# A fused four-layer graph kernel: the last layer's first counts, its feature groups and the first degree sums in another order

**Profile.** The page is one execution under the profiler, slowest core; times in us unless marked ns, Lnnn a source line. Parts: engine busy times, 40 slices in busy tenths (PEclk is TensorE's granted clock), DMA queues, the critical chain, the costliest instruction groups (busy, mean ns, idle before and its releaser), DMA issues.

```text
span 1109.5 us, 42005 instructions
## 1 busy us (share of the span) xinstructions
PE 1060.6 (96%) x16560; PEld 685.2 (62%) x16560; DVE 884.8 (80%) x1494; ACT 653.1 (59%) x1614; POOL 60.4 (5%) x138
## 2 busy tenths in 40 slices
PE   7889999999999978999999999999899999999996
PEld 6565666666666656666666666666555565655654
DVE  4989999999999975477887878787777667667675
ACT  2776778787878743323232332323267778778785
POOL 2000000000000001101010110101011000000000
PEclk9999999999999999999999999999999999999998
DMA  9999999999999606788989898998470495444301
GB/s 273 351 335 318 358 361 361 363 362 362 363 361 366 232 26 192 251 284 258 313 272 309 275 309 281 286 290 277 95 144 1 95 222 114 95 95 95 71 0 24
DMA packets 266954, 261.84 MB, mean 236 GB/s; under 512 B 26220, under 2 KB 266900, under 8 KB 266900
## 3 DMA queue, kind: packets, MB, share of 16 engines
q1 hardware_dynamic: 265936, 260.97, 77.4%
q10 hardware_dynamic: 964, 0.15, 0.1%
HBM read 232.25 MB, written 27.53 MB: 234 GB/s over the span
## 4 chain that ended last, share of the span: by engine, by line
PE 90%; ACT 4%; DVE 3%; issue 2%; ACTq 0%; POOL 0%; DVEq 0%; POOLq 0%
PE ps L498 31%; PE ps L540 25%; PE ps L720 8%; PE ps L751 7%; PE ps L753 7%; PE ps L553 7%; PE ps L491 1%; ACT at L983 1%; PE ps L524 1%; ACT work L839 1%; PE ps L477 1%; PE ps L727 1%; PE ps L664 1%; PE ps L689 0%; ACT ez L794 0%
## 5 line engine op out<-in xcount | busy, mean ns | idle before, releaser
L1079 DVE STREAM_TRANSPOSE at<-nat 128x1024 f32<-128x1024 f32 x380 | 436.8, 1209 | 44.8 <-PE ps L553 42.2
L498 PE MATMUL ps<-nat,ez 128*64 128x256 f32 x3200 | 357.9, 382 | 3.6 <-issue 2.9
L540 PE MATMUL ps<-at,xT 32*64 32x512 f32 x3840 | 336.4, 596 | 1.3 <-issue 1.3
L540 PE MATMUL ps<-at,tv 32*64 32x512 f32 x1280 | 325.0, 596 | 0.0
L498 PEld LDWEIGHTS ps<-nat,ez 128*64 128x64 f32 x3200 | 230.2, 137 | 117.8 <-issue 10.0
L983 ACT ACTIVATE at<-ps 128x512 int16<-128x512 f32 (+1 forms) x480 | 218.1, 528 | 64.5 <-PE ps L753 64.2
L1390 DVE CAST wr<-at 128x512 fp32r<-128x512 bf16 (+1 forms) x480 | 171.0, 387 | 82.3 <-ACT at L983 60.5
L839 ACT ACTIVATE work<-at 128x1280 bf16<-128x1280 f32 x154 | 193.3, 1256 | 0.5
L828 ACT ACTIVATE xT<-tv 32x128 f32<-32x128 f32 x480 | 147.5, 307 | 38.6 <-DVE tv L1242 31.4
L553 PEld LDWEIGHTS ps<-at,xT 32*64 32x64 f32 x3840 | 122.4, 131 | 58.8 <-issue 55.9
L540 PEld LDWEIGHTS ps<-at,xT 32*64 32x64 f32 x3840 | 117.6, 131 | 40.3 <-issue 40.0
(11 more groups left out here) (145 smaller groups left out, 651.8 us busy)
## 6 DMA issues: line engine op xcount, KB each, us to landing
nat<-in_adj SPq DMA_DIRECT2D x390, 512.0 KB, 7.1
mask_t<-hT SPq DMA_DIRECT2D x80, 320.0 KB, 6.9
nat<-mask_t SPq DMA_DIRECT2D x64, 320.0 KB, 6.9
at<-mask_t SPq DMA_DIRECT2D x16, 320.0 KB, 10.2
xa<-in_x SPq DMA_DIRECT2D x5, 256.0 KB, 4.8
ez<-xb SPq DMA_DIRECT2D x16, 80.0 KB, 2.2
out_x<-xa SPq DMA_DIRECT2D x16, 80.0 KB, 2.0
W<-in_L_gnn_W_u ACTq DMA_DIRECT2D x2, 16.0 KB, 3.8
```

What stands on the lines that cost most here:

```text
L498: return mm(tacc[h * F:(h + 1) * F, 0:PW], ez[:, k, :], nat[:, k, :], start=opens, stop=(k >= K - 2), skip_group_check=True)
L540: last = mm(hacc[h * F:(h + 1) * F, q * BANK:(q + 1) * BANK], x_of_quadrant(par_, q, x, j), cols[:, h, :, :], start=(first and c == 0), st ...
L1079: V.transpose(quad[par_][:, :, GK * grp:GK * (grp + 1), :].rearrange("p c k a -> p k c a"), nat[:, GK * grp:GK * (grp + 1), :].rearrange(" ...
```

**Timings so far.**

| | us |
|---|---|
| median of 3 runs (1109.35 to 1112.74) | 1110.22 |
| the profiled execution, its time | 1111.18 |
| the profiled execution, its span | 1109.5 |
| TensorE busy (PE) | 1060.6 (96%) |
| VectorE busy (DVE) | 884.8 (80%) |
| ScalarE busy (ACT) | 653.1 (59%) |
| GpSimd busy (POOL) | 60.4 (5%) |
| chain that ended last: PE, ACT, DVE, issue | 90%, 4%, 3%, 2% |
| L983, the bits from the counts, mean of one (ACT) | 0.528 |
| L839, a degree sum, mean of one of its two instructions (ACT), busy in all | 1.256, 193.3 |

**Task.**

```python
x = layernorm(x + L0(x, adj))   # h = adj @ (adj.T @ e), e = x plus a scaled x @ W per node kind; norm of h
x = layernorm(x + L1(x, adj))   # deg = adj.sum(axis=0) + 1; dinv = deg ** -0.5
                                # relu(dinv * (adj.T @ z + z) + b), z = dinv * (x @ W1)
x = layernorm(x + L2(x, adj))   # Ax = adj @ x; 1 - 0.1 * x - 0.01 * sum(x * Ax, axis=1)
x = layernorm(x + L3(x, adj))   # below

def L3(input, adj, weight, bias):
    support = input @ weight                 # "the W3 product"
    mask = (adj != 0)
    rank = cumsum(mask, axis=1)
    deg = rank[:, -1:]
    k = minimum(deg, 100.0)
    pos = rank - (deg - k)
    w = mask * where(pos > 0, 0.5 ** (k - pos), 0.0)
    return w @ support + bias
```

**Patch.**

1. The last two of the three banks for the counts are exchanged in part: part 1 is counted in `tacc`, part 2 in a main bank that is read out late. The counts of step 0 start directly behind the last product of the second pass, and the transposes of the first feature group stand between the counts of parts 1 and 2. The first group's turn in the last adds comes one block earlier.
2. VectorE does the first stages of the second feature group behind the first casts and the first low half. For that group VectorE makes the subtraction that GpSimd made before.
3. The stages from the product to the copy of the turned features come one step earlier against the steps of the row group; the turn, the W3 product, and the high and low half stay at their steps, so that the W3 product comes a step behind the copy.
4. Of the eight degree sums of the first panel, ScalarE makes five in their place, and three behind the second panel's `clear_tacc`.

```diff
--- before.py
+++ after.py
@@ -66,6 +66,7 @@
     CW = [BANK, BANK, RW - 2 * BANK]
     NC = len(CW)
     RB = RW // P
+    EARLY_DEG = 5
     LATE_DEG = 2
     assert N == NB * 2 * BANK and NP % 2 == 0 and NP >= 6 and 2 * F == P and RB * Q == K
 
@@ -223,7 +224,7 @@
 
         NVARS0, NVARS1 = NB + 1, NB
 
-        cnt = [hacc[:, 4 * BANK:5 * BANK], hacc[:, 3 * BANK:4 * BANK], tacc[:, 0:CW[2]]]
+        cnt = [hacc[:, 4 * BANK:5 * BANK], tacc, hacc[:, 3 * BANK:3 * BANK + CW[2]]]
         acc = [hacc[:, 2 * BANK:3 * BANK], hacc[:, BANK:2 * BANK], hacc[:, 0:CW[2]]]
 
         FSTEPS, FROOT = 5, 2
@@ -232,9 +233,9 @@
         F0 = [0, 4, 8]
         SLOT = [0, 4, 0]
 
-        LEAD = 11
+        LEAD = 12
         (T_TURN, T_PRODUCT, T_OUTER, T_CENTER, T_SQUARE, T_VAR, T_ROOT, T_INVERSE, T_XT, T_XT_OUT,
-         T_XW, T_HIGH, T_LOW) = -2, 0, 1, 3, 4, 5, 6, 6, 8, 9, 9, 10, 11
+         T_XW, T_HIGH, T_LOW) = -1, 0, 1, 3, 4, 5, 6, 6, 8, 9, 10, 11, 12
 
         def due(n, d):
 
@@ -463,8 +464,9 @@
                 b, w = order(1)[i], hg[i % 2][:, :, :]
                 outer, u = (sm[:, c, b * KB:(b + 1) * KB].rearrange("p (n a) -> p n a", a=1).broadcast_to([P, KB, F])
                             for c in (6, 5))
-                pool.wait_ge(outer_ready, i)
-                pool.tensor_tensor(w, xb[:, b * KB:(b + 1) * KB, :], outer, ALU.subtract).then_inc(less_outer, 1)
+                if i > 1:
+                    pool.wait_ge(outer_ready, i - 1)
+                    pool.tensor_tensor(w, xb[:, b * KB:(b + 1) * KB, :], outer, ALU.subtract).then_inc(less_outer, 1)
                 pool.wait_ge(u3_ready, i)
                 pool.tensor_tensor(xb[:, b * KB:(b + 1) * KB, :], w, u, ALU.mult).then_inc(x_ready[2], 1)
 
@@ -643,11 +645,7 @@
                 pe.wait_ge(sq_ready[0], NB)
                 back_turned(1, 0)
                 later_panels(1)
-                last_adds(1, 3)
-                turn_x(2, 0, order(1)[0], xb, turn[0])
-                pe.wait_ge(hT_ready[1], 3)
-                pe.wait_ge(hT_ready_v[1], 2)
-                turn_group(1, 1)
+                last_adds(1, 2)
 
             def turn_group(s, i):
 
@@ -735,7 +733,7 @@
                         turn_group(1, i)
                 for i in due(n, T_XT):
                     turn_x(2, i, order(1)[i], xb, turn[i % 2])
-                for i in ([0] if n == 0 else due(n, T_XW)):
+                for i in due(n, T_XW):
                     project_x(2, i, turn[i % 2], 3)
 
             def row_group(r, first):
@@ -744,6 +742,9 @@
                         wait_alone(pe, mask_in[n // KB], r * 16 * XS + 16 * XS)
                     for c in range(NC):
                         cols = slice(c * BANK, c * BANK + CW[c])
+                        if first and (n, c) == (0, 2):
+                            turn_x(2, 0, order(1)[0], xb, turn[0])
+                            pe.wait_ge(hT_ready_v[1], 2)
                         if n > 0 or not first:
 
                             wait_alone(pe, bits_ready, (r * K + n - 1) * NC + c + 1)
@@ -759,6 +760,10 @@
                     if n == FINISH[0] + 4 and not first:
                         pe.wait_ge(o_read, r * NC - 2)
                         turn_out(r - 1, 2, turn[0])
+                    if first and n == 0:
+                        project_x(2, 0, turn[0], 3)
+                        pe.wait_ge(hT_ready[1], 3)
+                        turn_group(1, 1)
                     if n % KB == 1 and first:
                         pe.wait_ge(v_ready[2], n // KB + 1)
                     if n > 0:
@@ -769,6 +774,8 @@
                         groups_step(n)
 
             pe.wait_ge(halves_ready, 1)
+            pe.wait_ge(hT_ready[1], 1)
+            pe.wait_ge(back_read[1], NP)
             row_group(0, True)
             with pe.Fori(1, Q) as r:
                 row_group(r, False)
@@ -829,10 +836,10 @@
                                                         tv[par_][x * QP:(x + 1) * QP, :, :], copy)
                     last.then_inc(trep_ready[s][x], 1)
 
-            def degrees(p, par_, n):
+            def degrees(p, par_, lo, hi):
 
                 act.wait_ge(quad_ready[0], (p + 1) * NG)
-                for c in range(n):
+                for c in range(lo, hi):
                     if c >= 2 or not (isinstance(p, int) and p == 0):
                         act.wait_ge(deg_done, p * C + c - 1)
                     slot = spill[:, (c % 2) * RW:(c % 2 + 1) * RW].rearrange("p (k a) -> p k a", k=K)
@@ -846,13 +853,15 @@
                     nc.scalar.activation(turned_gamma, bank_of(0)[:, 0:P], copy).then_inc(turned_g_out, 1)
                 act.wait_ge(tT_ready[0], p + 1)
                 clear_tacc(0)
+                if isinstance(p, int) and p == 1:
+                    degrees(0, 0, EARLY_DEG, C)
                 act.wait_ge(tv_ready[0], p + 1)
                 clear_back(0)
                 if isinstance(p, int) and p == 0:
                     act.wait_ge(centered_g, 1)
                     nc.scalar.activation(centerg[:, :], bank_of(1)[:, 0:P], copy).then_inc(turned_g_out, 1)
                 spread(0, p, par_)
-                degrees(p, par_, n)
+                degrees(p, par_, 0, n)
 
             def extra_out(s):
 
@@ -899,7 +908,7 @@
                 if b:
                     centered_out(b - 1)
             centered_out(NB - 1)
-            first_panel(0, 0)
+            first_panel(0, 0, EARLY_DEG)
             first_panel(1, 1)
             with act.Fori(1, NP // 2 - 1) as h:
                 first_panel(2 * h, 0)
@@ -959,26 +968,33 @@
             squares_of_w3(0)
             root(NVARS0, order(1)[0] * KB, KB)
             main_out(1, (2, 0))
-            turned_out(2, 0, turn[0][:, :])
+
+            def high_half(i):
+
+                act.wait_ge(xw_done[2], i + 1)
+                b = order(1)[i]
+                nc.scalar.activation(s2[:, b * KB:(b + 1) * KB, 0:F], turn[i % 2][:, :].rearrange("p (n f) -> p n f", n=KB),
+                                     copy, scale=W_UNIT).then_inc(high_ready, 1)
 
             def groups_step(n):
+                if n == 0:
+                    high_half(0)
                 for i in due(n, T_SQUARE):
                     squares_of_w3(i)
                 for i in due(n, T_ROOT):
                     root(NVARS0 + i, order(1)[i] * KB, KB)
                 for i in due(n, T_XT_OUT):
                     turned_out(2, i, turn[i % 2][:, :])
-                for i in ([0] if n == 0 else due(n, T_HIGH)):
-                    act.wait_ge(xw_done[2], i + 1)
-                    b = order(1)[i]
-                    nc.scalar.activation(s2[:, b * KB:(b + 1) * KB, 0:F], turn[i % 2][:, :].rearrange("p (n f) -> p n f", n=KB),
-                                         copy, scale=W_UNIT).then_inc(high_ready, 1)
+                for i in due(n, T_HIGH):
+                    high_half(i)
 
             def row_group(r, first):
 
                 for n in range(K):
                     for c in range(NC):
 
+                        if first and (n, c) == (0, 2):
+                            turned_out(2, 0, turn[0][:, :])
                         act.wait_ge(cnt_done, (r * K + n) * NC + c + 1)
                         nc.scalar.activation(wbits[c][n % 2], cnt[c], ACT.Relu).then_inc(bits_ready, 1)
                     if n == 0 and not first:
@@ -1285,18 +1301,18 @@
                 mean, outer = (sm[:, c, b * KB:(b + 1) * KB] for c in (0, 6))
                 link(V.tensor_reduce(outer, w, AX_X, ALU.add))
                 ins = V.tensor_scalar(outer, outer, R_CONST, None, ALU.mult)
-                if i == 0:
+                if i <= 1:
                     link(ins)
                     link(V.tensor_tensor(w, group(xb, b), over_f(outer, KB), ALU.subtract))
                 else:
                     ins.then_inc(outer_ready, 1)
-                    dve.wait_ge(outer_ready, i)
+                    dve.wait_ge(outer_ready, i - 1)
                 link(V.tensor_tensor(mean, mean, outer, ALU.subtract))
 
             def less_mean(i):
                 b, w = order(1)[i], hg[i % 2][:, :, :]
-                if i:
-                    dve.wait_ge(less_outer, i)
+                if i > 1:
+                    dve.wait_ge(less_outer, i - 1)
                 V.tensor_tensor(w, w, over_f(sm[:, 0, b * KB:(b + 1) * KB], KB), ALU.subtract).then_inc(cen_ready, 1)
 
             def sum_and_variance(i):
@@ -1332,12 +1348,8 @@
                     sum_and_variance(i)
                 for i in due(n, T_INVERSE):
                     inverse_root(NVARS0 + i, order(1)[i] * KB, KB, u3_ready, i)
-                for i in ([0] if n == 0 else due(n, T_LOW)):
+                for i in due(n, T_LOW):
                     low_half(i)
-
-            for n in range(-LEAD, 0):
-                groups_step(n)
-
 
             def finish(r, c, i):
 
@@ -1388,6 +1400,10 @@
                         if n * NC + c >= 4 or not first:
```

(4 more changed lines are left out.)

**Effect.** Change in run time: -0.54%.

The changed kernel takes 1104.40 us (median of 5 runs, 1100.35 to 1104.84) against 1110.22 us (median of 5 runs, 1108.88 to 1112.74). The ratio is 0.9946 with a 95% interval of 0.9929 to 0.9962: 6.0 us less of 1110.2 us, between 4.2 and 7.9 us.

The account below looks back on a forecast made before the run. TensorE bounds both adjacency passes; a ring of TensorE, ScalarE and VectorE holds the last layer's first row group. First pass 2.0, start 0, later groups 6.0 us: 1110.2 - 8.0 = 1102.2 us, range 1097.5 to 1107.5 us.

Parts of the forecast that it names:

- The W3 product behind its copy: Last layer's four later feature groups: W3 product no longer behind the same step's ScalarE bits and copy; 0.9 us each.
- The centering off the low half's way: Last layer's four later feature groups: VectorE's 0.60 us subtraction no longer just ahead of the low half; 0.6 us each.
- Times four: Last layer's later feature groups: 1.5 us in each of four groups, 6.0 us.
- The new start: Start of the last layer: earlier counts' gain used up by second group's first stages and ScalarE's square; 0 us.
- The first pass: First adjacency pass: three degree sums moved behind the clearing take 3.8 us out of ScalarE's way; 2.0 us kept.
- clock term: First pass, second panel: products after the idle time ran at a lower granted clock; could give back 1.4 us.

**Why the prediction was right, and where its terms were off.**

The forecast was 1102.2 us, 8.0 us less. Measured were 1104.4 us, 6.0 us less by the ratio.

In the last layer's first row group, each feature group passes from ScalarE's copy of the turned features to TensorE's W3 product and ends with VectorE's low half. From one low half to the next are eight steps, here called an eight.

**The main cause of the measured gain** is that two waits left the chain in the last layer's first row group, once in each of its four later feature groups: TensorE's wait for the copy that the W3 product reads, and VectorE's subtraction (the centering of the next group) ahead of the low half. With the stages moved by one step alone the kernel took 1105.66 us against 1109.44 us, 4.3 us less, and the stretch from the last product of the second pass to the fifth low half took 72.65 us against 77.72 us; the whole change took 72.53 us. Each full eight of steps went from 17.18 to 15.60 us, at a granted clock of 1.00 in both.

**The W3 product behind its copy, forecast 0.9 us in each group: right.** TensorE runs its instructions in order, so a product that waits for a ScalarE copy of the same step holds up the next counts too, and with them ScalarE's next bits. With the copy put back to the product's step alone an eight took 0.97 us more.

**The centering off the low half's way, forecast 0.6 us in each group: right.** With the centering alone put back, an eight took 0.61 us more, which is the duration of VectorE's one subtraction there. An instruction of 0.6 us cost its whole length because it stood between a late input and the engine that all others waited for.

**Times four: the mis-sized step.** The sum took 1.5 us for each of four groups, 6.0 us. With the stages moved alone three eights gave 1.57 us each, the last one 0.98 us (16.39 to 15.41 us): no next group is centered there, so only the product's term was to be had. That is 5.7 us, and the start costs 0.5 us of it in the changed kernel's trace, so that 5.2 us are left.

**The new start, forecast 0 us: right within about a microsecond, and for the reason given.** The forecast was that what the earlier counts gain is used up by the second group's first stages and ScalarE's square, which now stand ahead of the second step. Starting the counts directly behind the last product brought the first weighing 3.2 us nearer to it, and the second one was 0.4 us further off than before. In between TensorE waited 3.43 us for bits that stood behind ScalarE's square, which waited for VectorE's stages of the second group; before, that group's first stages ran from 806.30 us on, beside the first counts and the first group's W3 product. Without any of the new start, the same stretch took only 0.12 us more. With the square alone taken out of the way, the second weighing followed 3.52 us behind the first instead of 5.31 us, and VectorE's own block held the rest. The balance rests on one trace each, and the clock moves it: with only the ScalarE copy put back, which leaves this start as it is, the granted clock was 1.00 instead of 0.73 and 0.84, and the first low half came 0.95 us nearer to the last product.

**The first pass, forecast 2.0 us: right in size; its clock term isn't separated.** With the degree split alone the kernel took 2.4 us less (0.8 to 4.2 us), and the first pass's last product ended 2.4 us earlier. The forecast said that VectorE would bound what is kept, and that the lower clock could give back 1.4 us. The first is in the trace of the split alone: the chain of waits runs through VectorE's masks and transposes up to the clearing. The second isn't shown. In that trace the granted clock of 48 to 52 us is 1.00, and before it was 0.59: of the two levels, 1.2 and 2.4 GHz, the lower one was granted for most of that stretch, after 3.15 us of idle TensorE. The Trainium skill, "TensorE: Matmul & The Clock Gate", Part 1, says that activity releases a throttle that is otherwise on, and these two traces agree: 3.15 us idle before the lower clock, 0.81 us idle and no lower clock in the same place. But with the stages moved alone, where all eight sums are in place, the lower clock fell at 32 to 36 us (0.61), TensorE waited 1.51 us for the clearing, the 48 products behind it took 2.68 us instead of 4.07 us for 47, and after another lower stretch at 76 to 84 us the first pass ended at 401.70 us, against 401.08 us before. So the lower clock falls without such a wait too, and what the split gives back of it can't be read off these traces.

**Why two traces differ by more than the kernels do.** The marks of two traces without the split and of five with it show how much of the 10.9 us between the two profiles belongs to the executions and not to the change:

```
                              end of pass 1   second pass   granted clock,
                                                            402 to 482 us
before                            401.08         399.50        0.94
stages moved alone                401.70         396.73        0.98
degree split alone                398.72         399.42        0.94
changed kernel                    397.55         397.43        0.98
changed, centering put back       398.79         401.18        0.91
changed, copy put back            398.96         397.54        0.96
changed, square later             400.43         396.62        0.98
```

The second pass takes between 396.6 and 401.2 us, and between 396.7 and 399.5 us in the first three, where its code is the same. It follows the granted clock of its first 80 us: the lower the clock, the longer the pass. The changed kernel's trace has one of the shorter ones, 2.07 us less than before's, and its first pass was the shortest of all with the split, 398.9 us on average against 401.4 us for the two without. That average difference of 2.5 us agrees with the 2.4 us by time; the 3.5 us between the two profiles does not belong to the change alone. The two parts measured alone add up to 2.4 + 4.3 = 6.7 us, and the whole gave 6.0 us; the marks alone would say 2.5 + 5.2 = 7.7 us. All these lie in the interval of 4.2 to 7.9 us, and the forecast's 8.0 us just outside it. What is left between 6.0 and 7.7 us is not resolved.

The clock is in the times too. Of the 22 executions of the kernel before, the six with a mean granted clock of 0.991 took 1107.4 to 1108.6 us, the four with 0.987 took 1110.1 to 1114.3 us; a straight line through all 22 gives about 1.1 us for each 0.001. The executions of the split alone had 0.9903 on average, those of the stages alone 0.9877, those of before 0.9891. By an estimate from that line, some 1.3 us of the split's 2.4 us go with the clock, and at the clock of before the stages alone would have gained some 1.5 us more than their 4.3 us. Whether the changes move the clock, or these executions happened to have it, isn't shown.

**What to carry to other kernels.**

When several engines run a pipeline in program order, put a consumer one step behind its producer, and look for the one instruction that stands between the latest input and the engine that the others wait for: it costs its whole duration in each round, however idle its engine is elsewhere. Starting work earlier is worth nothing if what was run beside it before now stands behind it in a queue; follow the second and third step, not the first. And before a difference between two traces is explained, measure a stretch that the change doesn't touch, and its granted clock: here that stretch alone moved by 2 us.

**What the runs showed of the hardware.**

The second pass is the same instructions in all seven traces, but for the place of one group's turn at its end, and its length differs by 4.6 us (396.6 to 401.2 us), over 1% of it. It is 396.6 to 397.4 us where the granted clock of 402 to 482 us is 0.98, and 401.2 us where it is 0.91. In the start of the last layer the granted clock over four microseconds was 0.50 before (804 to 808 us), 0.73 in the changed kernel (796 to 800 us), and with the square moved it fell twice, 0.63 in 800 to 804 us and 0.73 in 808 to 812 us, with 1.00 between them. TensorE had been idle for 1.57 us in that stretch of 1.00, while an idle time of 3.43 us in the changed kernel was followed by 1.00. With only the copy put back TensorE was idle for 3.57 us in the same place, and the clock was 1.00 throughout. From the first panel to the second, the same code with the same idle times of 0.78 and 0.64 us had a clock of 1.00 before and of 0.61 with the stages moved alone (32 to 36 us). So the idle time just before doesn't by itself tell whether the clock falls. The Trainium skill, "TensorE: Matmul & The Clock Gate", Part 1, says that the number of matmuls at the lower clock varies between runs of the same kernel; that is in line with the 22 executions of the kernel before, whose mean granted clock lies between 0.987 and 0.991.
